# First attention of a four-layer kernel: three score banks, one value bank, two steps moved to GpSimd, new places in the row of heads

**Profiler page.** One profiled execution on the slowest core, in us unless ns is written; L12 is line 12 of the kernel. 1 busy time (PEld: TensorE's weight loads), 2 busy tenths in 40 slices (PEclk: granted clock), 3 DMA queues, 4 the chain that ended last, 5 costly groups with the idle time before them and its releaser, 6 DMA issues. The chain is left out here.

```text
span 468.3 us, 8705 instructions; the slowest of 8 cores (459.5 to 468.3 us)
## 1 busy us (share of the span) xinstructions
PE 398.6 (85%) x3021; PEld 270.9 (58%) x3021; DVE 243.1 (52%) x768; ACT 269.7 (58%) x570; POOL 150.2 (32%) x334
## 2 busy tenths in 40 slices
PE   5688978879889876999987988997975788899996
PEld 2464544544555533588874645875742443589996
DVE  6785687776767724087565612256533471301233
ACT  5285666666776784686654746613740274798400
POOL 7434424153342112469763242702312030000000
PEclk9798999999999999998999999989999799988999
DMA  5533544535437301831106940007020000000000
GB/s 157 118 98 109 135 113 121 130 120 134 124 117 184 127 1 16 231 105 41 27 3 170 339 160 9 0 12 209 3 70 0 1 0 1 7 1 0 1 1 11
DMA packets 39793, 37.56 MB, mean 80 GB/s; under 512 B 3731, under 2 KB 36678, under 8 KB 38726
## 3 DMA queue, kind: packets, MB, share of 16 engines
q1 hardware_dynamic: 39750, 37.01, 28.2%
HBM read 29.78 MB, written 7.21 MB: 79 GB/s over the span
## 5 line engine op out<-in xcount | busy, mean ns | idle before, releaser
L699 DVE TENSOR_REDUCE a_nmax<-bank 128x2 f32<-128x512 f32 x128 | 84.9, 688 | 39.1 <-PE bank L409 38.4
L625 ACT ACTIVATE a_probs<-bank 128x512 f32<-128x512 f32 x128 | 74.8, 601 | 40.7 <-PE bank L428 39.8
L1644 PE MATMUL bank<-xnT,expert_weights 128*128 128x256 f32 x324 | 79.7, 404 | 0.5 <-ACT xnT L219 0.5
L1644 PEld LDWEIGHTS bank<-xnT,expert_weights 128*128 128x128 f32 x324 | 64.0, 202 | 13.3 <-issue 2.5
L409 PE MATMUL bank<-ks,qs 96*128 96x256 bf16 x256 | 49.6, 275 | 7.8 <-DVE a_nmax L699 4.6
L1663 PE MATMUL bank<-expert_weights,f_hidden 128*128 128x128 f32 x452 | 53.6, 281 | 0.6 <-issue 0.6
L428 PE MATMUL bank<-qs,ks 128*128 128x256 bf16 x256 | 49.8, 277 | 5.0 <-ACT qs L593 4.6
L1663 PEld LDWEIGHTS bank<-expert_weights,f_hidden 128*128 128x128 f32 x452 | 53.4, 197 | 1.1 <-issue 0.7
L126 PE MATMUL bank<-identb 128*128 128x512 bf16 x167 | 46.2, 409 | 6.8 <-PEq L88 6.8
L1966 POOL TENSOR_TENSOR f_hidden<-ctxT 128x256 f32<-128x256 f32 x49 | 35.8, 745 | 19.1 <-ACT ctxT L1762 17.3
L447 PE MATMUL bank<-a_probs,vaug 128*32 128x256 f32 x512 | 34.9, 390 | 1.0 <-ACT a_probs L625 1.0
(11 more groups left out here) (335 smaller groups left out, 622.1 us busy)
## 6 DMA issues: line engine op xcount, KB each, us to landing
expert_weights<-in_f_weights SPq DMA_DIRECT2D x8, 1024.0 KB, 12.9
expert_weights<-in_f_weights SPq DMA_DIRECT2D x8, 792.0 KB, 6.7
ks<-a_k_dram SPq DMA_DIRECT2D x32, 96.0 KB, 3.3
expert_weights<-in_f_weights SPq DMA_DIRECT2D x4, 768.0 KB, 12.4
qs<-a_q_dram SPq DMA_DIRECT2D x14, 192.0 KB, 2.9
a_k_dram<-a_parts SPq DMA_DIRECT2D x8, 192.0 KB, 2.2
a_q_dram<-a_parts SPq DMA_DIRECT2D x7, 192.0 KB, 2.3
ks<-a_k_dram SPq DMA_DIRECT2D x6, 192.0 KB, 3.4
```

Source lines behind the costliest of these rows:

```text
L625: act.activation(probs[:, h % (2 * QUARTER), :], c.psum[SCB[h % 2]][:, :], ACT.Exp, scale=SCALE).then_inc(exp_done, 1)
L699: dve.tensor_reduce(nmax[:, h // 8, :, h % 8], c.psum[MAXB[h % 2]][:, :].rearrange("p (t k) -> p t k", t=2), AXX, ALU.max, negate=True).th ...
L1644: ins = pe.matmul(bank[:, k * OWN_COLUMNS:(k + 1) * OWN_COLUMNS], w[:, e, b, :], c.xnT[:, 0:OWN_COLUMNS], start=True, stop=True)
```

**Old kernel.**

- time before, median of 3 runs: 471.56 us (468.96 to 473.57)
- the profiled execution: own time, span of its slowest core: 470.02 us, 468.3 us
- spans of the 8 cores: 459.5 to 468.3 us
- TensorE matmul busy: 398.6 us (85%)
- VectorE busy: 243.1 us (52%)
- ScalarE busy: 269.7 us (58%)
- GpSimd busy: 150.2 us (32%)
- L625, ScalarE, exponentials of the first attention: 128 x 601 ns, 40.7 us idle before them

**Task.**

```python
x = x + _L0_xattn_ref(_layernorm(x), ctx_1024, Wq, Wk, Wv, Wo, bo)   # the part that is changed
x = x + _L0_ffn_ref(_layernorm(x), ...)
...                                                                # three more attentions and feed-forward layers

def _L0_xattn_ref(x, context, Wq, Wk, Wv, Wo, bo):     # x, context: (8, 256, 128), 16 heads of 8 channels
    q = (x @ Wq.T).reshape(b, s, H, hd).transpose(0, 2, 1, 3)
    k = (context @ Wk.T).reshape(b, s, H, hd).transpose(0, 2, 1, 3)
    v = (context @ Wv.T).reshape(b, s, H, hd).transpose(0, 2, 1, 3)
    att = jax.nn.softmax(jnp.einsum('bhqd,bhkd->bhqk', q, k) * scale, axis=-1)
    o = jnp.einsum('bhqk,bhkd->bhqd', att, v)
    return o.transpose(0, 2, 1, 3).reshape(b, s, c) @ Wo.T + bo
```

**Change tried.** The scores go round in three banks instead of two, and the weighed values have one bank instead of two, so that each half of the heads waits until the half before it has been copied. The later batches' normalisation (`norm.scale` on batches 4 to 7) and the laying out of the values with their column of ones (`take_v`) are GpSimd's instead of VectorE's; VectorE takes the reciprocals for all later batches at once, ahead of the first step. The places of the steps in each engine's row of heads are now named constants, and most have other values. The preparation uses other banks for the first values and for the turned tiles of batches 2 and 3. The comparisons with `h` that use the names stand where the old numbers stood.

```diff
@@ -191,6 +191,10 @@
         self.take_inverse(dve, g)
+        self.scale(dve, g, src, dst)
+    def scale(self, dve, g, src, dst):
         for t in self.of(g):
@@ -279,11 +283,17 @@
-        MAXB, SCB, PVB, AUX, TAIL = (0, 1), (2, 3), (4, 5), 6, 7
-        STACK_BANKS, V_BANKS = SCB + PVB, PVB + (TAIL, PVB[1])
+        MAXB, SCB, PVB, AUX, TAIL = (0, 1), (2, 3, 4), 5, 6, 7
+        STACK_BANKS, V_BANKS = SCB + (PVB,), (SCB[1], SCB[2], TAIL, PVB)
         auxb = c.psum[AUX][:, :].bitcast(BF16)
...
         V_AFTER = (7, 8, 9, 11)
+        WEIGH_AT, QK_AT, LAST_HEADS_AT, TURN_O_AT, LAST_MAX_AT, OUT_AT, NORM_AT, HEADS_AT, MAX_AT = 1, 3, 3, 7, 6, 11, 11, 15, 13
+        TAKE_QK_AT, LAST_PV_AT, TAKE_LAST_MAX_AT, TAKE_O_AT, PV_AT, COPY_NORM_AT, TAKE_MAX_AT = 3, 0, 6, 9, 9, 13, 13
+        TAKE_LAST_HEADS_AT, ADD_AT, TAKE_HEADS_AT, MEASURE_AT = 3, 11, 15, 15
         FIRST_WARM = 9
@@ -387,9 +397,7 @@
                 pe.wait_ge(ctx_in[g], 16)
-                if V_BANKS[g] in V_BANKS[:g]:
-                    pe.wait_ge(v_copied, V_BANKS.index(V_BANKS[g]) + 1)
-                elif V_BANKS[g] == TAIL:
+                if V_BANKS[g] == TAIL:
                     pe.wait_ge(k0_split, 1)
@@ -418,8 +426,12 @@
-                bank = c.psum[SCB[h % 2]]
-                at_least(pe, exp_done, H * b + h - 1)
+                bank = c.psum[SCB[(H * b + h) % len(SCB)]]
+                at_least(pe, exp_done, H * b + h - len(SCB) + 1)
+                if b == 0 and h in (1, 2):
+                    pe.wait_ge(v_copied, h)
+                if b == 0 and h == 0:
+                    pe.wait_ge(norm.copied, PREPARED)
                 if h % 4 == 0:
@@ -431,20 +443,19 @@
                 if quarter % 2 == 0:
-                    at_least(pe, pv_read, 2 * b + quarter // 2 - 1)
+                    at_least(pe, pv_read, 2 * b + quarter // 2)
                 if quarter == 0:
...
                     pe.wait_ge(v_copied, CHUNKS)
-                    pe.wait_ge(norm.copied, PREPARED)
...
                         h = QUARTER * quarter + j
-                        i = pe.matmul(c.psum[PVB[quarter // 2]][32 * j:32 * j + 32, columns], c.vaug[:, u, t, h, :],
+                        i = pe.matmul(c.psum[PVB][32 * j:32 * j + 32, columns], c.vaug[:, u, t, h, :],
                                       probs[:, h % (2 * QUARTER), t * S:(t + 1) * S], start=(t == 0), stop=(t == 1))
@@ -489,35 +500,35 @@
                         max_scores(b + 1, 1 - u, h - LAG)
-                    if h % QUARTER == BEHIND - 1:
+                    if h % QUARTER == WEIGH_AT:
                         if h >= QUARTER:
...
                             weigh(b - 1, 1 - u, H // QUARTER - 1)
-                    if h == 1 and not last:
+                    if h == QK_AT and not last:
...
                         project_qk(b + 2)
-                    if h == 4 and not first:
+                    if h == LAST_HEADS_AT and not first:
                         turn_heads(b - 1, 1)
-                    if h == 7 and not first:
+                    if h == TURN_O_AT and not first:
                         turn_o(b - 1)
-                    if h == 6:
+                    if h == LAST_MAX_AT:
...
                         turn_max(b, 1)
-                    if h == 10 and not first:
+                    if h == OUT_AT and not first:
                         project_out(b - 1)
-                    if h == 10 and b + PREPARED < B:
+                    if h == NORM_AT and b + PREPARED < B:
...
                         norm.tensor(pe, c.xn, b + PREPARED, AUX, norm.normed, 1)
-                    if h == 12:
+                    if h == HEADS_AT:
                         turn_heads(b, 0)
-                    if h == 14 and not ends:
+                    if h == MAX_AT and not ends:
@@ -562,9 +573,9 @@
-                    pe.wait_ge(v_copied, 1)
+                    pe.wait_ge(stack_copied, 1)
                     for g in range(2, PREPARED):
-                        norm.tensor(pe, c.xn, g, PVB[0], norm.normed, g - 2)
+                        norm.tensor(pe, c.xn, g, SCB[0], norm.normed, g - 2)
             for b in range(B):
@@ -597,7 +608,7 @@
                 at_least(act, heads_turned, 2 * (b - 1) + half + 1)
-                act.activation(pv[:, half, :], c.psum[PVB[half]][:, :], ACT.Copy).then_inc(pv_read, 1)
+                act.activation(pv[:, half, :], c.psum[PVB][:, :], ACT.Copy).then_inc(pv_read, 1)
@@ -622,22 +633,22 @@
                         at_least(act, pv_ready, H * b + h - QUARTER)
-                    act.activation(probs[:, h % (2 * QUARTER), :], c.psum[SCB[h % 2]][:, :], ACT.Exp,
+                    act.activation(probs[:, h % (2 * QUARTER), :], c.psum[SCB[(H * b + h) % len(SCB)]][:, :], ACT.Exp,
                                    scale=SCALE).then_inc(exp_done, 1)
-                    if h == 3 and not first:
+                    if h == LAST_PV_AT and not first:
                         take_pv(b - 1, 1)
-                    if h == 8 and not first:
+                    if h == TAKE_O_AT and not first:
                         take_o(b - 1)
-                    if h == 2 and not last:
+                    if h == TAKE_QK_AT and not last:
                         take_qk(b + 2)
-                    if h in (6, 7):
-                        take_max(b, u, 1, h - 6)
-                    if h == 10:
+                    if 0 <= h - TAKE_LAST_MAX_AT < 2:
+                        take_max(b, u, 1, h - TAKE_LAST_MAX_AT)
+                    if h == PV_AT:
                         take_pv(b, 0)
-                    if h == 11 and b + PREPARED < B:
+                    if h == COPY_NORM_AT and b + PREPARED < B:
                         norm.scalar(act, b + PREPARED, AUX, 1)
-                    if h >= 14 and not ends:
-                        take_max(b + 1, 1 - u, 0, h - 14)
+                    if 0 <= h - TAKE_MAX_AT < 2 and not ends:
+                        take_max(b + 1, 1 - u, 0, h - TAKE_MAX_AT)
@@ -664,7 +675,7 @@
             take_max(0, 0, 0, 1)
-            norm.scalar(act, 2, PVB[0], 0, PREPARED - 2)
+            norm.scalar(act, 2, SCB[0], 0, PREPARED - 2)
             take_values(3)
@@ -681,15 +692,6 @@
                 dve.tensor_tensor(dst[:, 2, :], rest[:, 0, :], dst[:, 1, :], ALU.subtract).then_inc(done, 1)
-            def take_v(b, u):
-                if b == 0:
-                    dve.wait_ge(values_cleared, 2)
-                dve.wait_ge(v_copied, b // 2 + 1)
-                at_least(dve, pv_ready, H * (b - 1))
-                dve.tensor_copy(c.vaug[:, u, :, :, 0:HD],
-                                values[:, 2 * b:2 * b + 2, :].rearrange("p t (h d) -> p t h d", h=H)).then_inc(v_taken, 1)
@@ -739,17 +741,13 @@
                         head_max(b + 1, h - LAG)
-                    if h == 5 and not first:
+                    if h == TAKE_LAST_HEADS_AT and not first:
                         take_heads(b - 1, 1)
-                    if h == 6 and b + PREPARED < B:
-                        norm.normalise(dve, b + PREPARED, c.x, c.xn)
-                    if h == 11 and not first:
+                    if h == ADD_AT and not first:
                         add_out(b - 1)
-                    if h == 10 and not ends:
-                        take_v(b + 1, 1 - u)
-                    if h == 15 and not first:
+                    if h == MEASURE_AT and not first:
                         measure(b - 1)
-                    if h == 13:
+                    if h == TAKE_HEADS_AT:
                         take_heads(b, 0)
@@ -771,7 +769,9 @@
                     norm.normalise(dve, h - 6, c.x, c.xn)
-            take_v(0, 0)
+            dve.wait_ge(norm.rooted, norm.groups)
+            later = slice(PREPARED * OWN, TILES)
+            dve.reciprocal(norm.rstd[:, later], norm.rstd[:, later]).then_inc(norm.inverted, 1)
             for b in range(B):
@@ -835,6 +835,21 @@
+            def take_v(b, u):
+                if b == 0:
+                    pool.wait_ge(values_cleared, 2)
+                pool.wait_ge(v_copied, b // 2 + 1)
+                at_least(pool, pv_ready, H * (b - 1))
+                pool.tensor_scalar(c.vaug[:, u, :, :, 0:HD],
+                                   values[:, 2 * b:2 * b + 2, :].rearrange("p t (h d) -> p t h d", h=H),
+                                   1.0, 1.0, ALU.mult, ALU.mult).then_inc(v_taken, 1)
+            def normalise(b):
+                pool.wait_ge(norm.inverted, PREPARED + 1)
+                norm.scale(pool, b, c.x, c.xn)
             def add_bias(b):
@@ -850,12 +865,17 @@
             split_max(0, 0)
+            take_v(0, 0)
...
                 split_max(b, 1)
+                if b + 1 < B:
+                    take_v(b + 1, 1 - b % 2)
                 if b + 2 < B:
                     split_qk(b + 2)
+                if b + PREPARED < B:
+                    normalise(b + PREPARED)
                 if b + 1 < B:
...
                 add_bias(b)
```

**Predicted.** No engine was full in the first attention; in-order TensorE, the fullest, had short waits to win. Normalisation 5.5 us plus half of 11 us at the turning of heads made 11 us off 471.56: 461 us, range 452 to 471.

**After the run.** The edit saved 4.1% of the run time.

| | before | after |
|---|---|---|
| median | 470.83 us (4 runs) | 452.87 us (450.62 to 454.47, 4 runs) |
| ratio, 95% interval | | 0.959 (0.955 to 0.963) |
| profiled execution: own time, span of its slowest core | 470.02, 468.3 us | 453.82, 452.1 us |
| first to last exponential of the first attention, median of 8 cores | 143.3 us | 123.0 us |

The kernel is 18 us faster. The gain lies between the first and the last exponential of the first attention, called the attention's length from here on. The lengths of the single cores after are 121.3 to 126.5 us, before 141.9 to 145.3. The later stages are unchanged: from the last exponential to the end it is 289.9 us before and 290.5 after (median of 8 cores). In some executions of the experiments further down, the cores of a die had a lower granted clock and took longer; the times and lengths given are those of the others alone.

The account below looks back on a forecast made before the run.

Parts of the forecast that it names:

- The sum of 11 us: First attention: 5.5 us from the normalisation plus 5.5 us from the turning-of-heads waits, off 471.56 us, giving 461 us.
- one pair of moves: Turning of heads: addition four heads earlier, second half's copy three heads before its own; half of 11 us counted.
- The third score bank: First attention's scores: it lets TensorE run one head further ahead of ScalarE; no size given.
- The normalisation's 5.5 us: Normalising moved to GpSimd: TensorE's maxima waited 1.37 us for VectorE in each of four batches, 5.5 us.
- The waits that were read: First attention, 45 to 145 us: TensorE, fullest and in order, has short waits that are what can be won.
- The danger named: One values bank: ScalarE waits about 1 us per copy, two a batch, plus stalled scores; about 477 us.

**Why the prediction was wrong in its size.**

The way was right and the place too: 461 us were forecast from 471.56, with a range of 452 to 471; the kernel took 452.87, at the range's lower edge, and the whole gain lies in the first attention. The sum of 11 us was too small against 18 us of the kernel's time and 20 us of the attention's length, the time from the first to the last exponential of the first attention (median of 8 cores). By terms:

- **The main cause of the gain is the new places of the steps in the row of heads.** With all of them put back into the changed kernel it took 461.32 us where 0.959 of the time before there would be 449 us, and the attention was 15.6 us longer. Given to the kernel before alone, they took it from 466.02 to 456.98 us.
- The prediction counted one pair of moves: TensorE, where it turns the heads, had waited for VectorE's addition and for ScalarE's copy of the weighed values, and half of those waits, 5.5 us, was taken as won. The size came out about right: with the copies, the turning and the division behind it at their old places the kernel was about 4 us slower and the attention 5.7 us longer. But the mechanism was only in part the one named, so that this is partly luck: the waits for the addition and the copy came back by 1.4 us in 100 us, and ScalarE's wait for scores by 7.5 us.
- **The step that failed is the sum's list of terms.** It gave nothing to the projection's move from head 1 to head 3 (5.4 us of the attention when put back) or to the moves of the output and the normalised tiles (4.4 us). With the projection directly behind a weighing TensorE held 1.97 us of work between two scores; VectorE ran dry, the chain through VectorE and GpSimd came 0.96 us later, and TensorE waited for GpSimd's normalised tiles at head 11, 1.41 us instead of 0.44. The output's and tiles' moves, too, count in the batches that normalise a later one: put back, they cost about 1 us in each of those four and 0.3 us in each of the next three. TensorE waits 2.7 instead of 1.5 us for GpSimd's normalisation in 100 us then; through what the rest acts is not seen.
- The third score bank was named and given no price. With two banks in the changed kernel the attention was 8.3 us longer and TensorE's weight loads waited 18.6 us in 100 us for exponentials; in the kernel's time it was 3 us, since the slowest core lost less than the median one. With the places old, the banks and GpSimd's work together gained 5.2 us of the attention (143.3 to 138.2), the places alone 7.3, all together 20.7: 8 us exist only when both are there. The sum treated its parts as independent.
- The normalisation's 5.5 us was too large: with it and the values back on VectorE the attention was 3.1 us longer and the kernel's time no different within what the runs tell. The price was TensorE's wait for VectorE's maxima, 4.1 us in three batches, taken where the two normalising instructions took 1018 ns each in mean; with the new places the same ones, on VectorE in the same head, took 663 ns in mean, a pair 0.67 us where GpSimd's subtraction of two tensors began at its end and 1.53 us where it began inside it, and the batch of the first pair lost nothing, that of the second 1 us. GpSimd needs 792 ns for each, and TensorE waited for GpSimd instead (1.5 us in three batches). The Trainium skill, Perfetto Trace Analysis, "Optimizing Scalar/DVE Operations", says that the two engines share a read port, so that moving work between them may not help; the pairs that end together with GpSimd's subtraction agree with it, and so does the small gain, though no run took GpSimd's work away to prove the port.
- The waits that were read bound less than was thought. The matmul row showed some 15 us idle in 100, which looks like a ceiling. Per head, idle time fell from 0.173 to 0.054 us (14.9/86 and 5.5/103), and "busy" time from 0.990 to 0.917 us (85.1/86 and 94.5/103) with the same matmuls: short stops between pipelined matmuls seem to sit inside busy time. The Trainium skill, Perfetto Trace Analysis, "Tensor Engine Instruction (MATMUL, LD_WEIGHTS)", calls the reported end of a matmul a model; this trace agrees, as 16 weighing matmuls shown with 1.07 us are followed by the next after 1.00 us. The weight loads had a row of their own for exponentials, in the kernel before, 45 to 145 us:

```profile
PEld bank L428 <- ACT a_probs L625: 8.4, 24, 0.7
```

  It pointed at the score banks, but does not price them: with two banks in the changed kernel the same wait was 18.6 us, and in the changed kernel with only the next batch's maxima back at their old place it was 9.7 us against 5.2, at no loss.
- The danger named, one bank of values that makes ScalarE wait about 1 us at each copy, came: 5.0 us of waits in 100 us, up to 0.8 us each. It did not stop TensorE, whose waits show none for that copy. Nor is it the one bank that makes ScalarE wait: the kernel before with the new places alone has two banks of values and waits 10.6 us there, up to 1.3 us each, with its copies at the same heads.

Left open: why the move of the next batch's maxima from head 14 to 13 gains nothing (without it the ratio was 0.954 against 0.959, with intervals that overlap), and how much the loads of the stacked keys now cost, for which the changed kernel's two slowest cores waited 4.5 and 3.2 us, and the others 0.3 to 2.8, against 1.5 to 2.9 us on the cores of the kernel before (no run isolated them). Nor did a run tell the third score bank from the one bank of values that pays for it.

**What to carry to other kernels.**

When several engines run fixed lists against each other, price a reordering by the longest run of work that the in-order engine puts between two hand-overs, and follow what a late hand-over delays through the other engines until it comes back: with the projection put back directly behind the weighing, TensorE held 1.97 us of work between two scores, and the delay came back to it ten heads later as a wait of 1.41 us instead of 0.44. Parts that loosen the same loop (a buffer more, better places, a lighter engine) may be worth more together than their sum. Read the idle time of the weight loads along with that of the matmuls, but as a hint and not as a price: 18.6 us of it went with 8.3 us lost, 9.7 us with none. A duration taken while a neighbour engine is at work is a price for that moment only.

**What the runs showed of the hardware that was not expected.**

Two VectorE instructions (subtract and multiply, 128x128 f32, SBUF to SBUF) took 0.67 us together beside a one-input GpSimd instruction, and 1.53 or 1.96 us where a two-input GpSimd subtraction of 128x512 f32 ran beside them; where that subtraction began behind them, within the pair's last 0.25 us, it took 1.26 instead of 1.16 us itself. On GpSimd one such instruction took 792 ns nearly every time (792 to 821).
